# Sums of the node's own features as matmuls over up to eight edge tiles, masked and added up on VectorE

## The edit

Before, the own sums of two tiles form one matmul of a 32-column one-hot (two windows of ten and filling) against 34 columns (32 in round 1), and four such pairs lie on four 32-row strips of PSUM; VectorE multiplies each half by a mask and adds the two. After, the eight tiles of a set form one matmul: their windows side by side are the 80-column weights, and their rows side by side are 136 columns (128 in round 1). Of the 80 x 136 result the eight diagonal blocks are wanted: VectorE multiplies all by a mask into a buffer in SBUF and then reduces over the eight. The batches become five of a block, of one or two such matmuls: at steps 4, 5 and 6, and at steps 0 and 2 of the next block. What hangs on the layout (turn, places, slots, masks, loads) goes from 128 rows to 80, and some buffers are laid out anew. The numbers of tiles that TensorE gathers (24 a block in round 0, 26 in round 1) stay.

```diff
@@ -32,15 +32,13 @@
 LEAD = 4
-DUO = 2
-DUOS = TQ // DUO
-ROW32 = 32
+OWN_OF = ((0, (0,)), (0, (1,)), (0, (2, 3)), (1, (0, 1)), (1, (2, 3)))
 LOOP_PAIRS = 7
 SLOTS = max(GT)
-PICKED = 2560
+PICKED = 3472
 PARTS = 2
...
@@ -152,7 +150,7 @@
         fold = sb("fold", [P, BPS * C])
-        mask = sb("mask", [P, DUO])
+        mask = sb("mask", [GROUP, TQ])
         mix = sb("mix", [SIDE + 2 * C, 2, 2 * C])
...
@@ -178,14 +176,15 @@
         shared = sb("shared", [P, PICKED + SLOTS * C * AR])
-        hot_sb = sb("hot_sb", [P, TSETS, BPS, DUOS, ROW32])
         pev = shared[:, 0:C * TPB * WIN].rearrange("p (i t n) -> p i t n", i=C, n=WIN)
+        hot_sb = shared[:, 2560:2560 + TSETS * BPS * GROUP].rearrange("p (j b t n) -> p j b t n", j=TSETS, b=BPS, n=WIN)
+        own = shared[0:GROUP, 3200:3200 + 2 * CA * TQ]
         near_tmp, far_tmp = (shared[:, lo:lo + CHUNK * TPB] for lo in (PICKED + 3 * C * AR, PICKED + 3 * C * AR + CHUNK * TPB))
         picked = shared[:, PICKED:PICKED + SLOTS * C * AR].rearrange("p (m c a) -> p m c a", m=SLOTS, a=AR)
-        agg_sb = sb("agg_sb", [P, TSETS, DUOS, ROW32])
-        agg_t = sb("agg_t", [P, 2, 2 * BPS, CNT + 1])
-        slot_of = sb("slot_of", [P, NSUP * 2 * BPS])
-        place = sb("place", [P, 2 * BPS, SPAN])
+        agg_sb = sb("agg_sb", [P, TPB * WIN])
+        agg_t = sb("agg_t", [GROUP, 2, 2 * BPS, CNT + 1])
+        slot_of = sb("slot_of", [GROUP, NSUP * 2 * BPS])
+        place = sb("place", [GROUP, 2 * BPS, SPAN])
         acc_all = sb("acc_all", [P, N + SPAN])
...
@@ -252,8 +251,8 @@
         ps_agg = ps_all[:, 4 * BANK:5 * BANK]
-        ps_own = [ps_agg[:, lo:lo + BPS * DUO * CA].rearrange("p (b w) -> p b w", b=BPS)
-                  for lo in (TPB * WIN, TPB * WIN + BPS * DUO * CA)]
+        ps_own = [ps_agg[0:GROUP, lo:lo + len(blocks) * CA * TQ].rearrange("g (u w) -> g u w", u=len(blocks))
+                  for _, blocks in OWN_OF for lo in (TPB * WIN if len(blocks) == 2 else 2 * SPAN,)]
         ps_mix = ps_all[:, 7 * BANK:8 * BANK]
...
@@ -617,14 +611,13 @@
                 act.wait_ge(s_agg, sup + 1)
-                act.copy(agg_sb[:].rearrange("p j q w -> p (j q) w")[:, :, 0:DUO * WIN],
-                         ps_agg[:, 0:TPB * WIN].rearrange("p (q w) -> p q w", w=DUO * WIN)).then_inc(s_agg_sb, 1)
+                act.copy(agg_sb[:], ps_agg[:, 0:TPB * WIN]).then_inc(s_agg_sb, 1)
 
                 act.copy(agg_t[:, buf].rearrange("p (b j) c -> p j b c", j=TSETS)[:, :, :, 0:C],
-                         ps_agg[:, 0:TSETS * BPS * C].rearrange("p (j b c) -> p j b c", j=TSETS, c=C)).then_inc(
+                         ps_agg[0:GROUP, 0:TSETS * BPS * C].rearrange("p (j b c) -> p j b c", j=TSETS, c=C)).then_inc(
                              s_agg_t, 1)
...
@@ -776,16 +769,16 @@
 
-            def own_sums(rnd, sup, buf, j):
-
+            def own_sums(rnd, sup, buf, n):
+
+                j, blocks = OWN_OF[n]
                 ca = CA if rnd == 0 else C
                 pe.wait_ge(s_hot_sb, sup * HPS + (j + 1) * STEPS_OF)
-                wait_pos(pe, s_sums, TSETS * sup + j - 1)
-                tiles = xg[:, buf].rearrange("p (j q u b) c -> p j b q u c", j=TSETS, q=DUOS, u=DUO)
-                for b in range(BPS):
-                    for q in range(DUOS):
-                        last = pe.matmul(ps_own[j][q * ROW32:(q + 1) * ROW32, b, 0:DUO * ca], hot_sb[:, j, b, q, :],
-                                         tiles[:, j, b, q, :, 0:ca], start=True, stop=True)
+                wait_pos(pe, s_own_cut, len(OWN_OF) * sup + n)
+                for u, b in enumerate(blocks):
+                    last = pe.matmul(ps_own[n][:, u, 0:TQ * ca], hot_sb[:, j, b].rearrange("p t n -> p (t n)"),
+                                     xg[:, buf].rearrange("p (j t b) c -> p j b t c", j=TSETS, b=BPS)[:, j, b, :, 0:ca],
+                                     start=True, stop=True)
                 last.then_inc(s_own, 1)
...
@@ -800,8 +793,8 @@
                 for j in range(TSETS):
-                    last = pe.matmul(ps_agg[:, j * BPS * C:(j + 1) * BPS * C],
-                                     agg_sb[:, j].rearrange("p q w -> p (q w)"), fold[:], start=True, stop=True)
+                    last = pe.matmul(ps_agg[0:GROUP, j * BPS * C:(j + 1) * BPS * C],
+                                     agg_sb[:, j * GROUP:(j + 1) * GROUP], fold[:], start=True, stop=True)
                 last.then_inc(s_turn, 1)
...
@@ -809,7 +802,7 @@
                     pe.wait_ge(s_agg_t, sup + 1)
-                    pe.wait_ge(s_sums, TSETS * (sup + 1))
+                    pe.wait_ge(s_sums, len(OWN_OF) * (sup + 1))
                     pe.wait_ge(s_place, sup + 1)
...
@@ -845,17 +838,24 @@
                                 pe.wait_ge(s_super, sup)
-                                own_sums(rnd, sup - 1, 1 - buf, 1)
+                                own_sums(rnd, sup - 1, 1 - buf, 3)
                                 aggregate(sup - 1)
                             if k == 2:
-                                pe.wait_ge(s_sums, TSETS * sup)
+                                pe.wait_ge(s_agg_sb, sup)
+                                own_sums(rnd, sup - 1, 1 - buf, 4)
                                 turn(sup - 1)
-                            if k in (4, 5):
-                                scatter(rnd, sup - 1, 1 - buf, k - 4)
+                        if k in (4, 5):
+                            if k == 4:
+                                wait_pos(pe, s_agg_t, sup)
+                            elif not is_first(i, par):
+                                pe.wait_ge(s_add, (sup - 1) * BPS + 2)
+                            own_sums(rnd, sup, buf, k - 4)
+                        if k in (4, 5) and not is_first(i, par):
+                            scatter(rnd, sup - 1, 1 - buf, k - 4)
                         if k == 6:
                                 pe.wait_ge(s_add, sup * BPS)
-                            own_sums(rnd, sup, buf, 0)
+                            own_sums(rnd, sup, buf, 2)
                         if not is_last(i):
...
@@ -887,10 +887,12 @@
                 pe.wait_ge(s_super, last_sup + 1)
-                own_sums(rnd, last_sup, last_buf, 1)
+                own_sums(rnd, last_sup, last_buf, 3)
                 aggregate(last_sup)
-                pe.wait_ge(s_sums, TSETS * (last_sup + 1))
+                pe.wait_ge(s_agg_sb, last_sup + 1)
+                own_sums(rnd, last_sup, last_buf, 4)
                 turn(last_sup)
+                pe.wait_ge(s_own_cut, len(OWN_OF) * (last_sup + 1))
                 scatter(rnd, last_sup, last_buf, 0)
...
@@ -1148,21 +1145,28 @@
 
-                dve.tensor_copy(hot_sb[:, k // STEPS_OF, :, k % STEPS_OF, 0:DUO * WIN].rearrange("p b (u n) -> p u b n", u=DUO),
+                at = 2 * (k % STEPS_OF)
+                dve.tensor_copy(hot_sb[:, k // STEPS_OF, :, at:at + 2, :].rearrange("p b u n -> p u b n"),
                                 hot[:, k % 2].rearrange("p (u b) n -> p u b n", u=2)).then_inc(s_hot_sb, 1)
 
-            def keep_own(rnd, sup, buf, j):
-
-                ca = CA if rnd == 0 else C
-                mine = agg_t[:, buf].rearrange("p (b j) c -> p j b c", j=TSETS)[:, j, :, C:C + ca]
-                first, second = (ps_own[j][:, :, u * ca:(u + 1) * ca] for u in range(DUO))
-                dve.wait_ge(s_own, TSETS * sup + j + 1)
-                if j == TSETS - 1:
+            def keep_own(rnd, sup, buf, n):
+
+
+                j, blocks = OWN_OF[n]
+                ca, count, many = CA if rnd == 0 else C, len(OWN_OF) * sup + n, len(blocks)
+                dve.wait_ge(s_own, count + 1)
+                if n == 3:
                     dve.wait_ge(s_agg_sb, sup + 1)
-                dve.tensor_scalar(mine, first, mask[:, 0:1], None, ALU.mult).then_inc(s_own_first, 1)
-                dve.wait_ge(s_own_first, TSETS * sup + j + 1)
-                dve.scalar_tensor_tensor(out=mine, in0=second, scalar=mask[:, 1:2], in1=mine, op0=ALU.mult,
-                                         op1=ALU.add).then_inc(s_sums, 1)
+                if n == 4:
+                    dve.wait_ge(s_agg_t, sup + 1)
+                wait_pos(dve, s_sums, count)
+                mine = own[:, 0:many * ca * TQ].rearrange("g (u c t) -> g u c t", u=many, t=TQ)
+                dve.tensor_tensor(mine, ps_own[n][:, :, 0:TQ * ca].rearrange("g u (t c) -> g u c t", c=ca),
+                                  mask[:].unsqueeze(1).unsqueeze(1).to_broadcast([GROUP, many, ca, TQ]),
+                                  ALU.mult).then_inc(s_own_cut, 1)
+                dve.wait_ge(s_own_cut, count + 1)
+                dve.tensor_reduce(agg_t[:, buf].rearrange("g (b j) c -> g j b c", j=TSETS)[:, j, blocks[0]:blocks[-1] + 1, C:C + ca],
+                                  mine, AX_X, ALU.add).then_inc(s_sums, 1)
 
...
@@ -1193,9 +1197,9 @@
                 wait_pos(dve, s_sc, 2 * sup)
```

(39 more changed lines are left out.)

## What the kernel has to compute

```python
w = jax.nn.relu(edgefeats @ fnet_w1 + fnet_b1) @ fnet_w2 + fnet_b2
W = w.reshape(-1, nc, nc)
deg = jax.ops.segment_sum(jnp.ones((edge_dst.shape[0],), hx.dtype), edge_dst, num_segments=n_nodes)
inv_deg = 1.0 / jnp.maximum(deg, 1.0)
for _ in range(NREPEATS):          # 2
    xj = hx[edge_src]
    m = jnp.einsum('ei,eio->eo', xj, W)
    agg = jax.ops.segment_sum(m, edge_dst, num_segments=n_nodes)
    agg = agg * inv_deg[:, None]
    hx = _gru_cell(agg, hx, gru_w_ih, gru_w_hh, gru_b_ih, gru_b_hh)
...
x = _layernorm(x + hx, axis=-1)
```

## The kernel as it stood

| | before |
|---|---|
| time, median of 3 runs | 5050.25 us (5040.42 to 5050.66) |
| profiled execution, its own time | 5047.65 us |
| span of that execution | 5045.9 us |
| TensorE matmul busy | 4879.6 us (97%) |
| VectorE busy | 4435.2 us (88%) |
| ScalarE busy | 3299.1 us (65%) |
| GpSimd busy | 3667.7 us (73%) |
| 1500 to 2000 us (round 0): TensorE, VectorE busy | 495.11 us, 430.82 us |
| 3000 to 3500 us (round 1): TensorE, VectorE busy | 499.99 us, 468.84 us |
| granted TensorE clock | 0.985 of full speed |

### Profiler output for the unedited kernel

The page is one execution under the profiler, slowest core; times in us unless marked ns, Lnnn a source line. Parts: engine busy times, 40 slices in busy tenths (PEclk is TensorE's granted clock), DMA queues, the critical chain, the costliest instruction groups (busy, mean ns, idle before and its releaser), DMA issues.

```text
span 5045.9 us, 125056 instructions
## 1 busy us (share of the span) xinstructions
PE 4879.6 (97%) x41816; PEld 4038.7 (80%) x41817; DVE 4435.2 (88%) x6724; ACT 3299.1 (65%) x5259; POOL 3667.7 (73%) x3879
## 2 busy tenths in 40 slices
PE   6999999999999999999969999999999999999997
PEld 4788888878888878888748888888888888888885
DVE  8888888888888888888848999999999999999996
ACT  4666666666666666666536767667676676776663
POOL 7677777767777777777747777777777777777773
PEclk9999999999999999999979999999999999999998
DMA  6121222222222212221211121221112212121210
GB/s 164 46 65 46 63 48 65 46 48 63 49 62 50 61 46 65 46 65 46 51 50 51 43 55 39 55 54 40 55 39 55 50 44 55 39 55 41 53 48 17
DMA packets 193534, 269.20 MB, mean 53 GB/s; under 512 B 93601, under 2 KB 161796, under 8 KB 180065
## 3 DMA queue, kind: packets, MB, share of 16 engines
q1 hardware_dynamic: 62353, 223.38, 13.4%
q0 software_dynamic: 123584, 31.88, 7.1%
q10 hardware_dynamic: 7026, 6.21, 0.5%
HBM read 201.25 MB, written 54.94 MB: 51 GB/s over the span
## 4 chain that ended last, share of the span: by engine, by line
PE 91%; issue 3%; POOL 3%; DVE 2%; DMA 0%; DVEq 0%; POOLq 0%; ACT 0%; SPq 0%
PE ps_all L761 58%; PE ps_all L773 10%; PE ps_all L763 9%; PE ps_all L748 5%; PE ps_all L796 4%; POOL xg L573 3%; PE ps_all L817 2%; PE ps_all L787 1%; PE ps_all L803 1%; DVE shared L1182 1%; DVE fan L1144 1%; PE ps_all L939 0%; DVE xg L1190 0%; DMA xg<-in_x,idx 0%; PE ps_all L909 0%
## 5 line engine op out<-in xcount | busy, mean ns | idle before, releaser
L761 PE MATMUL ps_all<-parts,src_hot 128*128 128x448 f32 x14400 | 3426.1, 373 | 7.3 <-DVEq L1068 6.9
L761 PEld LDWEIGHTS ps_all<-parts,src_hot 128*128 128x128 f32 x14400 | 2669.0, 189 | 328.3 <-issue 103.0
L573 POOL DMA_INDIRECT xg<-in_x,idx x1979 | 1875.4, 948 | 645.9 <-issue 554.5
L573 POOL DMA_INDIRECT xg<-h_rows,idx x1883 | 1777.3, 944 | 629.3 <-issue 528.3
L642 ACT ACTIVATE src_hot<-keys,neg_key 128x384 fp32r<-128x384 int16 (+1 forms) x3072 | 1680.6, 620 | 804.6 <-PE ps_all L763 795.4
L1182 DVE TENSOR_TENSOR shared<-ps_all,at_hot 128x448 f32<-128x448 f32 x2400 | 1392.5, 619 | 292.6 <-PE ps_all L763 271.5
L1190 DVE TENSOR_REDUCE xg<-shared 128x48 f32<-128x1344 f32 (+1 forms) x768 | 1237.8, 1612 | 81.7 <-DVE shared L1182 3.3
L1144 DVE TENSOR_TENSOR fan<-xg,ps_all 128x1280 f32<-128x1280 f32 x784 | 1159.9, 1479 | 121.7 <-DMA xg<-h_rows,idx 49.1
L646 ACT ACTIVATE src_hot<-src_hot 128x1536 fp32r<-128x1536 f32 (+1 forms) x768 | 1184.7, 1543 | 72.3 <-ACT src_hot L642 4.0
L763 PE MATMUL ps_all<-parts,src_hot 128*128 128x448 f32 x2400 | 879.9, 367 | 0.0
L773 PE MATMUL ps_all<-fan,h_sb 128*32 128x160 f32 x12544 | 597.4, 309 | 93.6 <-DVE fan L1144 91.1
(11 more groups left out here) (132 smaller groups left out, 1260.1 us busy)
## 6 DMA issues: line engine op xcount, KB each, us to landing
keys<-key_d SPq DMA_DIRECT2D x96, 832.0 KB
h_d<-h_sb SPq DMA_DIRECT2D x49, 1056.0 KB
h_sb<-h_d SPq DMA_DIRECT2D x49, 1056.0 KB
xg<-in_x,idx POOLq DMA_INDIRECT x1979, 2.4
xg<-h_rows,idx POOLq DMA_INDIRECT x1883, 2.4
ef<-in_ef_t SPq DMA_DIRECT2D x49, 420.0 KB
acc_all<-agg_t SPq DMA_DIRECT2D x1, 3161.0 KB
idx<-in_src_tiles SPq DMA_DIRECT2D x98, 32.0 KB
```

Source lines behind the costliest of these rows:

```text
L573: pool.indirect_dma_start(out=xg[:, buf, at, 0:C], out_offset=None, in_=rows_of, in_offset=bass.IndirectOffsetOnAxis(ap=idx[:, buf, at:at ...
L761: pe.matmul(ps_g[j], src_hot[k % 2][:, kb, j * P:(j + 1) * P], parts[:, m * WHOLE + kb, :], start=(kb == 0 and m == 0), stop=False)
```

## On the chip

The edit cost 2.5% of the run time.

| | before | after |
|---|---|---|
| time, median | 5047.63 us (5039.93 to 5050.66, 8 runs) | 5171.86 us (5167.91 to 5173.38, 8 runs) |
| span of the profiled execution | 5045.9 us | 5168.9 us |
| TensorE busy in 1500 to 2000 us, 3000 to 3500 us | 495.11, 499.99 us | 497.87, 499.71 us |
| VectorE busy in the same stretches | 430.82, 468.84 us | 447.63, 474.36 us |
| round 0, first to last step | 2481.0 us | 2512.8 us |

The changed kernel is slower: the ratio is 1.0247, with a 95% interval from 1.0236 to 1.0258, 124 us. Round 1 took 88.5 us of it and round 0 31.8 us (first start to last start of the edge products, from the TensorE timeline). The granted clock is 0.985 in both kernels.

A forecast was written before the change was run, and what follows sets the result against it. TensorE was taken to set the pace, VectorE to lengthen round 1. 49 blocks of 0.5 to 0.6 us plus 49 of 1.7 us made about 110 us, taken as 105 for overlap: 5155 us, between 5100 and 5210, 93% slower.

The forecast's parts named there:

- The path: Both rounds: TensorE sets the pace, with VectorE close behind it in round 1.
- The price of one matmul: New own-sum matmuls of 136 columns (128 in round 1): 0.23 us each, priced by the hidden layer's 264-column matmul.
- TensorE's sum: TensorE's net growth per block: about 0.5 us in round 0 and 0.7 us in round 1, all on its path.
- What the change takes away: Old own-sum batches on TensorE, two a block: 1.24 us in round 0, at most 0.96 us in round 1.
- What the change puts in: Eight own-sum matmuls a block on TensorE: 1.8 us in round 0, 1.7 us in round 1.
- VectorE's sum: VectorE's masks and adds: 4.2 us a block against about 1.2 before, 3.0 us more.
- Which engine makes round 1 longer: Round 1: VectorE's 3.0 us exceed 1.3 us of idle time; the remaining 1.7 us lengthen the block, covering TensorE's 0.7 us.
- the round 1 term: 49 blocks of round 1, each 1.7 us longer through VectorE's added work.
- The way to "not slower": Large matmuls at half price, VectorE's additions hidden: TensorE saves about 0.3 us a block, near 5020 us; 3% faster, 4% same.
- the turns: Narrower turns on TensorE may give back 0.1 us.

## Review

### Why the time came near while terms under it missed

The main cause of the loss is TensorE's own work in the longer own-sum matmuls and in the gaps beside them. With all of that kept and VectorE's additions cut to 8 columns a batch, the kernel still took 5160.4 us, 1.0228 times the kernel before beside it (5044.9 us); with the additions the ratio was 1.0247 (5171.9 us against 5047.6). So TensorE alone accounts for 115 of 124 us. Its block grew by 0.80 us in round 0 and by 1.61 us in round 1 (medians), and 49 blocks of each make 118 us.

- **The path.** The prediction had TensorE setting the pace, VectorE close behind in round 1. That held for the kernel before: there TensorE was busy 499.99 of 500 us in round 1, and VectorE's additions put into that kernel alone cost 68 us, all of it in round 1.
- **The price of one matmul.** It was put at 0.23 us for 136 columns, from the 264-column matmul of the hidden layer. In round 1 two matmuls of 128 columns ahead of the gather cost 0.42 us. The price held where the neighbours allow it.
- **TensorE's sum, the step that failed.** The prediction had TensorE's block 0.5 us longer in round 0 and 0.7 us in round 1. Measured were 0.80 and 1.61 us. Two of its terms were mis-sized.
  - What the change takes away was priced too high. An old batch of own sums was taken at 0.62 us in round 0 and at up to 0.48 us in round 1, the second from its listed length, and each was counted twice a block. At step 6 a batch cost 0.61 us in round 0 (6.19 - 5.58 from the median steps) and 0.37 us in round 1. At step 0, ahead of the aggregate, it cost only 0.39 and 0.29 us, as the aggregate's start shows with and without the batch ahead of it. So the two batches were worth 1.00 and 0.66 us a block, not 1.24 and 0.96. That is 0.24 of the 0.30 us missing in round 0 and 0.30 of the 0.9 us missing in round 1.
  - What the change puts in was taken at its streaming time, and what happens at its borders was left out. A single own matmul of round 1 between the products and the scatter, whose weights are 32 columns wide, cost 0.51 us, not 0.21. With only the order changed, own sums after the aggregate and the scatter, steps 0, 4 and 5 of round 1 lost 0.26, 0.33 and 0.33 us. With VectorE kept out of the way that order was worth 60.9 us: half of TensorE's share of the loss was gaps. In round 0 the order changed the block by 0.27 us only; there the 128-column matmul of the hidden layer already stands between the products and the scatter in either order, which fits, though no run took it away. By the Trainium skill, TensorEngine Tiling (Array Packing), Key Properties, changing the tiling mode, and not just the tile, drains TensorE. The traces agree: 0.11 us between the 32-column products and the own matmul, and 0.17 us between that and the scatter, beyond what the work itself takes.
- **VectorE's sum.** It was put at 4.2 us a block, 3.0 more. Measured in round 1 were 3.6 us, 2.4 more. The sum used round 0's columns for both rounds, and in round 0 an operation on 136 columns took 0.30 us, not 0.35, and one on 272 took 0.43, not 0.47. The line drawn through a 64-column and a 448-column operation lay too high between them.
- **Which engine makes round 1 longer.** The prediction let VectorE lengthen the block of round 1 by 1.7 us and cover TensorE's 0.7 us. It is the other way round: TensorE's 1.6 us cover VectorE's. VectorE's own limit came out at 1.1 us above the old block with the additions put into the kernel before (49.57 against 48.43 us a block), and at 1.4 us in the changed kernel with the better order (49.80 us); what makes these two differ is open. TensorE's 50.04 us in the changed kernel lie only 0.2 us above the second. That the time came out near, 5155 us predicted and 5171.9 measured, was luck: the round 1 term had the right size (1.7 us against 1.6) but was put down to the wrong engine, and TensorE's growth, priced 0.9 us a block too low, was covered by a VectorE growth that was priced 0.3 to 0.6 us too high.
- **The way to "not slower".** It needed matmuls at half the assumed price because weights load fewer times. Even by its own terms that would have given 0.2 us a block in round 1 and not 0.3 (half of 1.7 us, less 0.96 and less 0.1 for the turns). The own matmuls' records (two for a matmul) fell from 6272 to 1568 and nothing came back from that: in round 1 a batch of sixteen matmuls on four strips had cost 0.37 us (5.51 - 5.14, steps 6 and 1), and the four full-width matmuls that do its work cost 4 x 0.21 = 0.84 us, gaps aside.

### What to carry to other kernels

When a small matmul on strips of the array becomes a full-width one whose off-diagonal blocks are thrown away, count its columns against what the strips did side by side: the count of instructions said nothing about the time here. Price what is taken away at each place where it stands, since a neighbour may pay for the border anyway: the same old batch was worth 0.61 us in one step and 0.39 us in another. Add a term for every border at which the width in use changes, read from the starts of neighbouring groups in the timeline, and place a wide matmul beside other wide ones. Where two engines are near a tie, price both limits and take the larger; then a gain on one is given back as soon as it meets the other, as 0.6 of 0.9 us a block were here.

### What was not expected of the hardware

The two borders of one matmul cost more than the matmul: 0.28 us (0.11 going in, 0.17 coming out) for a matmul with 80 columns of weights and 128 moving columns, which takes 0.21 us ahead of the gather. And the same matmul can stand where it adds no border: from the start of the scatter to the start of the next group it is 0.59 to 0.61 us, whether the gather or an own matmul follows, and one placed there added only 5.80 - 5.62 = 0.18 us to the step. What follows the 32-column products starts 0.57 us after them when it is 32 columns wide too, and 0.68 us after them when it is 64, 80 or 128 columns wide. The wait is the same for these three widths, which points at the change and not at how much wider the next matmul is. That the gaps come from the change of width is read from these starts and from the change of order; no run changed the width alone.
